# Wavelet splits spread over POOL's slots, direct moves between on-chip tiles, and another order of the ramp

## What was changed

- The splits move some ten slots earlier (wave_cols from -30 to -40, wave_3 from -27 to -36); the dots stay at -28 to -20. RAMP replaces DOT_SHIFT and gives single pairs slots of their own; pair 1's gates and merges go to slots -9 to 5.
- EARLY_MERGES becomes 2: VectorE merges the second pair too, with the gates inside the merging instruction; ScalarE's scaling of that pair falls away.
- h_dram, qk_dram and fixed_dram are gone. A move (move_0, move_1) takes the merged tokens straight to h in six DMAs for an image; a put takes a part straight to the stack, in six DMAs for queries and six for keys. A put now waits for sb_done of the image that had the stack before.
- The feed-forward weights' maximum, sum, scale and split go from slots 1 to 6 to slots 20 to 24; those of the attention from -20 to -9 to -10 to -8.
- The multiplication by N_SCALE leaves POOL's inverse deviation and goes into the evictions of the transposed tokens. ln1_norm and ln2_norm each move by a slot.

```diff
@@ -43,27 +43,30 @@
 D1, D2, D3, DA = 0, 768, 960, 1008
-OFF = dict(load_h=-7, ln1_stats=-5, ln1_rstd=-4, ln1_norm=-3, tr1=-1, n1_out=0, qt=1, q_out=2, kt=2, k_out=3, put_q=3, put_k=4,
-           get_q=5, get_k=6, v=7, v_out=8, sa=10, top=18, mt=20, row=20, sb=23, pv=25, tb=26, half0=29, half1=33, res=34,
-           ln2_stats=36, ln2_rstd=37, ln2_norm=38, tr2=40, n2_out=41, up0=43, up1=44, up2=45, up3=46, relu0=44, relu1=45,
+OFF = dict(ln1_stats=-5, ln1_rstd=-4, ln1_norm=-2, tr1=-1, n1_out=0, qt=1, q_out=2, kt=2, k_out=3, put_q=3, put_k=4,
+           v=7, v_out=8, sa=10, top=18, mt=20, row=20, sb=23, pv=25, tb=26, half0=29, half1=33, res=34,
+           ln2_stats=36, ln2_rstd=37, ln2_norm=39, tr2=40, n2_out=41, up0=43, up1=44, up2=45, up3=46, relu0=44, relu1=45,
            relu2=46, relu3=47, down=48, mlp=49, out_add=50, store=51)
-FRONT = ("load_h", "ln1_stats", "ln1_rstd", "ln1_norm", "tr1", "n1_out", "qt", "q_out", "kt", "k_out", "put_q", "put_k",
-         "get_q", "get_k", "v", "v_out")
-FRONT_SHIFT = {1: -6, 3: -4}
-
-TOFF = dict(x_load=-33, wave_cols=-30, wave_rows=-29, wave_2=-28, wave_3=-27, dot0=-28, dot1=-26, dot2=-25, dots_2=-22,
+FRONT = ("ln1_stats", "ln1_rstd", "ln1_norm", "tr1", "n1_out", "qt", "q_out", "kt", "k_out", "put_q", "put_k", "v", "v_out")
+FRONT_SHIFT = {1: -1, 2: -1, 3: -4}
+
+TOFF = dict(x_load=-45, wave_cols=-40, wave_rows=-39, wave_2=-38, wave_3=-36, dot0=-28, dot1=-26, dot2=-25, dots_2=-22,
             dots_3=-20, sums=-18, logits=-18, expo=-17, gates=-17, scale_deep=-16, scale_1_0=-15, scale_1_1=-14,
-            scale_1_2=-13, merge_3=-15, merge_2=-14, merge_lo=-13, merge_hi=-12, merge_even=-11, merge_odd=-10, h_store=-9)
-DOT_SHIFT = {1: 3}
+            scale_1_2=-13, merge_3=-15, merge_2=-14, merge_lo=-13, merge_hi=-12, merge_even=-11, merge_odd=-10, move_0=-9, move_1=-5)
+
+RAMP = {0: dict(move_1=-8),
+        1: dict(dot0=-9, dot1=-8, dot2=-4, dots_2=-2, dots_3=-2, sums=0, logits=0, expo=1, gates=1, merge_3=1, merge_2=2,
+                merge_lo=3, merge_hi=3, merge_even=4, merge_odd=5, move_0=8, move_1=10),
+        2: dict(wave_cols=-3, wave_rows=-2, wave_2=-1, wave_3=0)}
 FIRST_SLOT = min(TOFF.values())
 LAST_SLOT = 8 * (IMAGES - 1) + max(OFF.values())
-W_GROUPS = (dict(max=-20, sum=-17, scale=-10, split=-9, matrices=(0, 3)),
-            dict(max=1, sum=3, scale=3, split=6, matrices=(3, 4)))
+W_GROUPS = (dict(max=-10, sum=-9, scale=-9, split=-8, matrices=(0, 3)),
+            dict(max=20, sum=22, scale=22, split=24, matrices=(3, 4)))
 W2_SLOT = 8
 FLOOR_SLOT = 5
 CONST_SLOT = -11
-EARLY_SPLITS, EARLY_MERGES = 1, 1
+EARLY_SPLITS, EARLY_MERGES = 1, 2
 GENERAL = ((0, "down", 0), (0, "tr2", 1), (1, "qt", 0), (2, "kt", 1), (3, "up0", 0), (4, "up1", 1), (5, "up2", 0),
...
@@ -100,11 +103,16 @@
     return (i, g) if not rest and 0 <= i < IMAGES else None
+def pair_slot(name, k):
+    return RAMP.get(k, {}).get(name, TOFF[name] + 16 * k)
+
+
 def pair_at(slot, name):
-    for k in range(PAIRS):
-        if slot == TOFF[name] + 16 * k + (DOT_SHIFT.get(k, 0) if name in ("dot0", "dot1", "dot2") else 0):
-            return k
-    return None
+    return next((k for k in range(PAIRS) if pair_slot(name, k) == slot), None)
+
+
+def sums_before(slot):
+    return sum(pair_slot("sums", k) < slot for k in range(PAIRS))
 def issued(slot, name, per=1):
...
@@ -384,7 +386,8 @@
                 engine.drain()
             if (k := pair_at(slot, "merge_even")) is not None and mine(k, EARLY_MERGES):
                 if k:
-                    engine.wait_ge(h_stored, 64 * k)
+                    for n in range(2):
+                        engine.wait_ge(h_in[n], 96 * k)
                 merge_cols(low[:], high[:], merged, ALU.add, 0)
             if (k := pair_at(slot, "merge_odd")) is not None and mine(k, EARLY_MERGES):
                 merge_cols(low[:], high[:], merged, ALU.subtract, 1)
...
@@ -414,14 +417,24 @@
                     sp.wait_ge(S["fixed_set"], 1)
                     sp.dma_start(rows_dram, fixed[:]).then_inc(fixed_put, 16)
                     sp.wait_ge(fixed_put, 16)
-                    sp.dma_start(fixed_dram.rearrange("a r j t -> (a r) j t"),
-                                 rows_dram.rearrange("o a r t -> (o a r) t").unsqueeze(1).to_broadcast(
-                                     [2 * (ROWS - MAX_ROW), DUOS, TOK])).then_inc(fixed_put, 16)
-                    sp.wait_ge(fixed_put, 32)
                     for t in range(2):
-                        dst = qk_dram[t, :, :, MAX_ROW:].rearrange("k g r j t -> (k g) (r j t)")
-                        src = fixed_dram[t].rearrange("r j t -> (r j t)").unsqueeze(0).to_broadcast(dst.shape)
-                        sp.dma_start(dst, src).then_inc(fixed_in, 16)
+                        for g in range(2):
+                            at = g * ROWS + MAX_ROW
+                            dst = stack[t][at:at + ROWS - MAX_ROW].rearrange("r k j t -> r (k j) t")
+                            src = rows_dram[0, t].unsqueeze(1).to_broadcast([ROWS - MAX_ROW, STACK_BUFS * DUOS, TOK])
+                            sp.dma_start(dst, src).then_inc(fixed_in, 16)
+
+                def move_tokens(i):
+                    k, n = divmod(i, 2)
+                    if i == 2 * k:
+                        sp.wait_ge(S["merged"], k + 1)
+                    if i >= H_BUFS:
+                        sp.wait_ge(S["h2_ready"], i - H_BUFS + 1)
+                    for s in range(2):
+                        at = n * W + s * 32
+                        for to, b, of, count in ((0, 0, 0, 16), (W, 1, 16, 8), (0, 1, 24, 8)):
+                            sp.dma_start(h[to:to + 8 * count, i % H_BUFS, b, s * P:(s + 1) * P],
+                                         merged[at + of:at + of + count]).then_inc(h_in[n], 16)
                 def body(slot):
                     if (i := image_at(slot, "row")) is not None:
...
@@ -429,44 +442,24 @@
                         dst = stack[0][MAX_ROW:MAX_ROW + ROWS + 1:ROWS, i % STACK_BUFS]
                         sp.dma_start(dst, neg_row[:]).then_inc(row_in[i % 2], 16)
-                    if (k := pair_at(slot, "h_store")) is not None:
-                        sp.wait_ge(S["merged"], k + 1)
-                        for n in range(2):
-                            for s in range(2):
-                                rows_of = h_dram[2 * k + n, :, s * P:(s + 1) * P]
-                                at = n * W + s * 32
-                                sp.dma_start(rows_of.rearrange("(b j) c -> b j c", j=8),
-                                             merged[at:at + 32, :, :]).then_inc(h_stored, 16)
+                    for n in range(2):
+                        if (k := pair_at(slot, f"move_{n}")) is not None:
+                            move_tokens(2 * k + n)
                     for t, name in enumerate("qk"):
                         if (i := image_at(slot, f"put_{name}")) is not None:
                             if i >= STACK_BUFS:
-                                sp.wait_ge(got[t][i % 2], 16 * ((i - STACK_BUFS) // 2 + 1))
+                                sp.wait_ge(S["sb_done"], DUOS * (i - STACK_BUFS + 1))
                             if i == 0:
-                                sp.wait_ge(fixed_in, 32)
+                                sp.wait_ge(fixed_in, 64)
                             for part, ready in ((0, f"{name}_hi"), (1, f"{name}_lo")):
                                 sp.wait_ge(S[ready], i + 1)
                                 for of, block_ in (Q_BLOCKS, K_BLOCKS)[t]:
-                                    if of == part:
-                                        dst = qk_dram[t, i % STACK_BUFS, :, block_ * HD:(block_ + 1) * HD]
-                                        sp.dma_start(dst.rearrange("g d j t -> (d j) g t"),
-                                                     parts[t][:, part]).then_inc(put_done[t][i % 2], 16)
-
-                    for t, name in enumerate("qk"):
-                        if (i := image_at(slot, f"get_{name}")) is not None:
-                            sp.wait_ge(put_done[t][i % 2], 48 * (i // 2 + 1))
-                            if i >= STACK_BUFS:
-                                sp.wait_ge(S["sb_done"], DUOS * (i - STACK_BUFS + 1))
-                            src = qk_dram[t, i % STACK_BUFS].rearrange("g r j t -> (g r) j t")
-                            sp.dma_start(stack[t][:, i % STACK_BUFS], src).then_inc(got[t][i % 2], 16)
-
-                    if (i := image_at(slot, "load_h")) is not None:
-                        sp.wait_ge(h_stored, 64 * (i // 2 + 1))
-                        if i >= H_BUFS:
-                            sp.wait_ge(S["h2_ready"], i - H_BUFS + 1)
-                        chunks = h_dram[i].rearrange("(c p) e -> p c e", c=CHUNKS)
-                        sp.dma_start(h[0:W, i % H_BUFS], chunks[:, 0::3]).then_inc(h_in[i % 2], 16)
-                        sp.dma_start(h[W:P, i % H_BUFS], chunks[:, 1:3]).then_inc(h_in[i % 2], 16)
```

(57 more changed lines are left out.)

## The program it belongs to

```python
# stage one, per image
for _ in range(3):
    cur, h, v, d = dwt2(cur);  details.append((h, v, d))
aw  = sigmoid(flat(cur) @ Wa + ba);  rec = cur * aw
for (h, v, d), (Wd, bd) in zip(reversed(details), det_params):
    w   = softmax(flat(h, v, d) @ Wd + bd)
    rec = idwt2(rec, h * w[0], v * w[1], d * w[2])
# stages two and three
h = rec + attn(layernorm(rec))      # chunks of 64 rows: previous, own, next; 16 heads of 16
h = h + ffn(layernorm(h))           # relu(x @ w1.T + b1), quantized; @ w2q.T + b2q, quantized
```

## Baseline

| what | before |
|---|---|
| median of 3 runs | 510.1 us (507.37 to 511.44) |
| profiled execution, its own time | 506.03 us |
| its span | 504.2 us |
| PE busy | 399.9 us (79%) |
| VectorE busy | 317.1 us (63%) |
| ScalarE busy | 264.7 us (52%) |
| POOL busy | 219.3 us (43%) |
| mean granted clock of TensorE | 0.925 |
| DMA moved, busy share | 53.13 MB, 34.9% |
| DMA to landing, median: merged to h_dram, h_dram to h | 2.6 us, 4.2 us |
| DMA to landing, median: parts to qk_dram, qk_dram to stack_q, stack_k | 2.0 us, 3.8 us, 4.5 us |
| PE busy, 202 to 227 us / 353 to 378 us | 21.38 / 25.00 us of 25 |

### One profiled run, no edit

How to read it: one execution, slowest core, us unless ns; L and a number is a source line. 1 busy time by engine, 2 the same in 40 slices (tenths; PEclk the granted TensorE clock), 3 DMA queues, 4 the chain that set the end, 5 groups by cost and what they waited for, 6 DMA issues and landing times.

```text
span 504.2 us, 12252 instructions
## 1 busy us (share of the span) xinstructions
PE 399.9 (79%) x4533; PEld 255.0 (51%) x4533; DVE 317.1 (63%) x854; ACT 264.7 (52%) x500; POOL 219.3 (43%) x422
## 2 busy tenths in 40 slices
PE   0004935884977999799979997999999999888974
PEld 0002512342434665466546664666666666555663
DVE  6896478574566866687657765877667665552230
ACT  1013212342653678277736773677575756677633
POOL 9805913931495139533963297318211110212130
PEclk9999965686676999899989998999999999999999
DMA  8531490256041444134514442344452323000011
GB/s 337 227 93 44 126 266 14 82 157 183 22 127 43 132 132 138 45 109 155 148 39 126 144 127 63 108 127 127 127 161 62 116 55 116 23 22 2 23 32 35
DMA packets 52158, 53.13 MB, mean 105 GB/s; under 512 B 4465, under 2 KB 46065, under 8 KB 51825
## 3 DMA queue, kind: packets, MB, share of 16 engines
q1 hardware_dynamic: 52098, 52.34, 34.9%
HBM read 31.20 MB, written 22.17 MB: 106 GB/s over the span
## 4 chain that ended last, share of the span: by engine, by line
issue 33%; PE 22%; POOL 19%; DVE 10%; POOLq 6%; DMA 4%; DVEq 2%; SPq 1%; ACT 0%
PE ps_g L903 9%; POOL var_eps L520 3%; PE ps_g L1058 3%; PE ps_h L931 3%; DVE dot_junk L833 2%; PE ps_a L914 2%; DMA h<-h_dram 2%; PE ps_b L922 2%; POOL low_in L308 2%; DVE tops L763 2%; POOLq L370 2%; POOL high L316 1%; POOL high_in L309 1%; POOL low L317 1%; POOL det L305 1%
## 5 line engine op out<-in xcount | busy, mean ns | idle before, releaser
L763 DVE TENSOR_REDUCE tops<-ps_a 128x10 f32<-128x640 f32 x128 | 105.2, 822 | 59.5 <-PE ps_a L914 57.8
L608 ACT ACTIVATE probs<-ps_b,exp_scale 128x768 f32<-128x768 f32 x128 | 115.2, 900 | 31.4 <-PE ps_b L922 31.2
L903 PE MATMUL ps_g<-wqkv_sb,w 128*128 128x256 f16 x768 | 93.9, 273 | 2.8 <-DVE wqkv_sb L773 2.8
L597 ACT ACTIVATE wqkv_sb<-ps_g,small_sb,w_scales 128x256 fp8e4<-128x256 f32 x128 | 65.3, 560 | 34.6 <-PE ps_g L903 34.2
L903 PEld LDWEIGHTS ps_g<-wqkv_sb,w 128*128 128x128 f16 x768 | 71.4, 98 | 21.2 <-issue 8.5
L914 PE MATMUL ps_a<-stack_k,stack_q 48*64 48x128 f16 (+1 forms) x1024 | 45.6, 256 | 32.6 <-DVE tops L763 32.6
L548 POOL TENSOR_TENSOR w_raw<-w_raw,h 128x512 f32<-128x512 f32 x16 | 20.3, 1268 | 102.4 <-DVE w_raw L796 102.3
L903 PE MATMUL ps_g<-n1t,wqkv 128*128 128x256 f16 x384 | 64.1, 313 | 0.0
L931 PE MATMUL ps_h<-probs,vals 128*32 128x192 f32 x1024 | 58.1, 347 | 0.0
L914 PEld LDWEIGHTS ps_a<-stack_k,stack_q 48*64 48x64 f16 x1024 | 19.4, 110 | 61.7 <-DVE tops L763 40.0
L922 PE MATMUL ps_b<-stack_q,stack_k 53*128 53x192 f16 x512 | 44.7, 254 | 1.6 <-ACT probs L608 1.6
(11 more groups left out here) (141 smaller groups left out, 623.6 us busy)
## 6 DMA issues: line engine op xcount, KB each, us to landing
stack_q<-qk_dram SPq DMA_DIRECT2D x16, 512.0 KB, 3.8
stack_k<-qk_dram SPq DMA_DIRECT2D x16, 512.0 KB, 4.5
qk_dram<-parts_q SPq DMA_DIRECT2D x48, 128.0 KB, 2.0
qk_dram<-parts_k SPq DMA_DIRECT2D x48, 128.0 KB, 2.0
xb<-x SPq DMA_DIRECT2D x8, 512.0 KB, 5.9
h_dram<-merged SPq DMA_DIRECT2D x32, 128.0 KB, 2.6
h<-h_dram SPq DMA_DIRECT2D x32, 128.0 KB, 4.2
out<-w_sb SPq DMA_DIRECT2D x16, 128.0 KB, 1.9
```

The lines of the kernel that those rows point to most:

```text
L597: last = nc.scalar.activation(hid_q[:, f, :], general(f"up{n}")[:, (f % 2) * TOK:(f % 2 + 1) * TOK], ACT.Relu, bias=b1[:, f:f + 1], scale= ...
L608: nc.scalar.activation(probs[:, j % 4], ps_b[:, :, 0:2 * SPAN], ACT.Exp, scale=exp_scale[:, 0:1]).then_inc(S["exp_done"], 1)
L763: V.tensor_reduce(tops[:, i % 2, j::DUOS, 1:6], ps_a[:, :, 0:5 * W].rearrange("p g (c t) -> p g c t", c=5), AX_X, ALU.max).then_inc(S["max ...
L903: last = mm(dst, weights(a, k), tokens(b, k), start=(bias is None and n == 0 and k == 0), stop=(n == len(HI_LO) - 1 and k == 1))
```

## Timing with the edit

The kernel now needs 4.8% less time.

The changed kernel takes 484.8 us (median of 4 runs, 484.11 to 486.65) against 510.1 us before; the ratio is 0.952, with an interval of 0.947 to 0.957. Its profiled execution took 484.11 us, with a span of 482.3 us.

The account below looks back on a forecast made before the run. It took late splits in POOL's queue to hold up the middle and DRAM trips the ramp: 510 - 17.5 (middle) - 10.5 (ramp 10, tail's inverse deviation 0.5) = 482 us, range 464 to 499.

Parts of the forecast that it names:

- the middle: Wavelet beside attention, about 157 to 335 us: early splits gain 5 of a pair's 6.25 us, 3.5 pairs, 17.5 us.
- ramp: Stretch before wavelet and attention run together: tile-to-tile moves replace store and reload, 5 us less, crossed twice, 10 us.
- Why the middle stalled: On POOL, splits come behind another pair's merges and the residual addition, so VectorE's dots and the product follow late; 6.25 us a pair.
- VectorE's exchange in the ramp: VectorE takes the second pair's merges from POOL and gives up the feed-forward weights' split there; the two cancel.
- The tail: End of the kernel, left as it is except for a shorter inverse deviation, which adds 0.5 us of gain.
- The other side: SP queue's 36 issues a pair and VectorE's second merge start scores 10 us later: about 520 us; slower by over 1%, 0.08.

## Afterwards

### Why the prediction was right

The forecast was 482 us, 464 to 499; the median is 484.8 us, ratio 0.952. The main cause of the gain is the new place of the splits in POOL's order. With those slots alone in the kernel before, the time was 478.2 us against 507.6 us beside it (ratio 0.943); with the old slots in the changed kernel it went up from 484.8 to 499.4 us. The rest of the change adds nothing to the early splits; where the splits are late, it gives 1.4%. The forecast had the middle nearly right in size and half right in cause. That its ramp came out at the right size is luck, since the cause that it named is not the one that the runs show.

In what follows, an image's mark is the start of VectorE's eviction of its second feed-forward product, read from the profiled execution of each kernel.

- **The middle, forecast 17.5 us: right in kind, somewhat too large.** The forecast took 5 us for each of 3.5 pairs of images. From image 0's mark to image 8's the change gained 14.1 us, in three steps of 4.6, 4.4 and 5.1 us. The half pair too much lies before image 0's mark, in what the forecast called the ramp.

- **Why the middle stalled: half wrong.** The forecast read the chain as VectorE's dots waiting for their bands. In a period of the kernel before, the dots waited 1.3 us; the normalisations waited 4.4 us for the inverse deviation, whose longest operation takes 0.70 us on a 128 x 2 tile, and which stood in POOL's queue behind splits and merges (one came up 8.9 us after its input was ready). VectorE walks its list in order, so the maxima of the scores stood behind that wait and TensorE behind the maxima (3.4 us). Asking for the inverse deviation a slot later gave little (504.3 us, ratio 0.996), and VectorE went on waiting. Moving the dots three slots later took their wait away and left the other. That kernel took 497.9 us (ratio 0.980); its one trace, of an execution of 503.0 us, shows no gain in the middle, and what gave the 2% is open, so a share of the dots is not excluded. Only early splits took both waits away.

- **The clock was missing from the sum.** Of 4.4 us gained per pair, 2.8 us are idle time of TensorE and 1.6 us a higher granted clock on the same work, which had run at about 0.50 for some two microseconds behind each stall. The forecast had both inside one difference of periods, so the sum was right without naming it.

- **The ramp, forecast 10 us for the moves: right size, wrong reason.** The change reached image 0's mark 9.5 us earlier. The forecast put that down to tokens that no longer cross DRAM, 5 us twice. (The second crossing on the chain of the kernel before is a reload of 4.82 us behind SyncE's issues and a store of queries, and no run gives the time of a move, for which 3.5 us was taken.) With the trip put back into the changed kernel the time was 486.1 us, the same ratio within its interval (0.953 against 0.952), and the mark came 3.3 us later. With the new split slots alone the trips stayed on the chain, and the mark still came 11.5 us earlier. What held the ramp was again POOL's order, at least in part: the merges of one pair lasted 19.3 us with the next pair's splits between them, 10.5 us without, and ended 5.4 us earlier. In the changed kernel VectorE makes these merges. There the old split slots put the mark back by 4.6 us of the 9.5; what gave the other 4.9 is not shown.

- **VectorE's exchange in the ramp, said to cancel: at best.** The full change came out behind its split slots alone (484.8 against 478.2 us, no execution of the one as short as any of the other). In the two profiled executions the full change lies 2.0 us behind at image 0's mark, 3.9 us at image 8's and 5.5 us at the end. After the change the ramp's chain runs through VectorE (busy 17.8 of 20 us from 40 to 60 us, where the kernel before had 10.2), so what saves a transfer there meets an engine that is full. Putting the feed-forward weights back gave 487.4 us, no gain. Giving the second pair's merges back to POOL was not tried, so the ramp's 2.0 us stay open. In the middle TensorE waited 1.4 us a pair for VectorE's eviction of the values in the full change, and 0.5 to 0.6 us with the split slots alone; the normalisations ahead of that eviction stand a slot later in the full change, and whether this is the reason was not tested. The last 1.6 us are the tail's.

- **The tail, forecast 0.5 us shorter: 1.6 us longer** in the profiled execution. All of it lies in one step, at a lower granted clock, as the last section shows; behind that step the tail took 58.98 us, and 58.96 us before. The 0.5 us that the forecast gave to the shorter inverse deviation do not show.

- **The other side** (SyncE's queue holding up the ramp with 36 issues a pair) did not come: no issue of SyncE stands on the ramp's chain any more.

### What to carry to other kernels

In a pipeline of fixed slots, look at what shares an in-order queue with bulk work: an operation of 0.7 us that others wait for is as late as everything put ahead of it. Move the bulk work that has time, not the reader of the small one. And before a ramp's gain is put down to a shorter transfer, test the reordering alone: here it gave more than the whole gain, 27 us in the profiled execution, with every long transfer in place.

### What the hardware showed that was not expected

**VectorE and POOL stretch one another.** The pair of normalisations takes 0.73 us where POOL has no large operation, and 2.00 us beside POOL's merge and first split; timelines of the kernel after, VectorE and POOL:

```profile
212.54 0.73 DVE L811 TENSOR_SCALAR n<-h,mean_var,rstd 128x256 f32<-128x256 f32 x2
...
234.68 2.55 POOL L322 TENSOR_TENSOR merged<-low,high 128x512 f32<-128x512 f32 x2
235.38 2.00 DVE L811 TENSOR_SCALAR n<-h,mean_var,rstd 128x256 f32<-128x256 f32 x2
237.47 1.68 POOL L310 TENSOR_TENSOR low_in<-xb 128x512 f32<-128x512 f32 x1 [0.24 <-issue]
...
238.92 1.45 DVE L811 TENSOR_SCALAR w_sb<-w_raw,mean_var,rstd 128x256 f32<-128x256 f32 x2
```

The first split, 1.04 us in the kernel before, takes 1.68 us here. Over all 32, a normalisation of h rose from 426 to 682 ns; first before, then after (groups of instructions; busy us, mean ns of one, idle before):

```profile
L820 DVE TENSOR_SCALAR n<-h,mean_var,rstd 128x256 f32<-128x256 f32 x32 | 12.3, 426 | 2.9 <-POOL rstd L522 2.8
```

```profile
L811 DVE TENSOR_SCALAR n<-h,mean_var,rstd 128x256 f32<-128x256 f32 x32 | 20.5, 682 | 1.0 <-POOL rstd L511 0.9
```

This is 8 us of VectorE's 17 us more. Behind the second of the two stretched pairs shown here (2.00 and 1.45 us) VectorE has one dot and then the eviction of the values, for which TensorE waits 1.4 us; that the stretching is part of why a pair still costs more than 45.2 us is likely and was not tested. By the Trainium skill, page "SBUF — State Buffer", section "SBUF: two separate sides", a VectorE instruction in a mode that uses two ports, or with two inputs in SBUF, shares one pair of ports with GpSimd, and whichever of the two starts first keeps the pair for its whole instruction while the other is blocked. The trace agrees in kind (0.73 to 2.00 us); in which mode the normalisation runs, and that the port is the cause, no run here shows.

**The clock can fall in the tail too, and the same pause need not make it fall.** After TensorE was busy 1.74 of 3.00 us from 404 to 407 us, it was granted 0.66 in the next window (kernel after, columns as above):

```profile
404.00:407.00 3.00, 1.74 (x30) 0.81 (x30) 2.83 (x7) 2.12 (x4) 0.83 (x1) 1.00 0.00 0
407.00:410.00 3.00, 2.97 (x35) 1.66 (x36) 0.82 (x1) 1.28 (x2) 1.56 (x2) 0.66 0.12 41
```

With the split slots alone in the kernel before, the same work and the same pause were followed by a granted clock of 1.00:

```profile
400.07:403.07 3.00, 1.75 (x30) 0.82 (x30) 2.83 (x7) 2.12 (x4) 0.83 (x1) 1.00 0.00 0
403.07:406.07 3.00, 2.96 (x48) 1.91 (x48) 0.82 (x1) 1.31 (x3) 1.55 (x2) 1.00 0.13 44
```

This step of the tail, from one eviction to the next, took 20.27 us in the first (403.05 to 423.32) and 18.67 us in the second (399.12 to 417.79): the 1.6 us that the tail lost. All eight traces have the pause. The clock fell behind it in two, the changed kernel and the changed kernel with its old split slots (20.23 us); the step took 18.66 or 18.67 us in the other six, among them two further variants of the changed kernel. So the loss does not come from the change as such, and what decides it is not shown.
